# Down-projection slabs in another order, two banks for transposed queries, and later Hadamards for the second block

### What does this kernel compute?

```python
xn = layernorm(x)
q, k, v = layernorm(xn) @ Wq, ... @ Wkv      # 16 heads of 128, one shared k and v
s = layernorm(softmax(l2norm(q) @ l2norm(k).T * 16) @ v @ Wout)
a = act_quant(xn)                             # per token, absmax, 8 bits
gate, up = a @ ternary(w_gate).T, a @ ternary(w_up).T
z = act_quant(fwht(silu(gate) * up))          # Hadamard transform over the 8192 columns
g = silu(z @ ternary(w_down).T)
out = x + s * g
# ternary(w): scale = 1/mean|w|; clip(round(w*scale), -1, 1)/scale
```

### What does the change do?

- `OT` goes from 29 to 27: the sums of the down slabs are done in 27 iterations instead of 29, and the ternary work gets 35 iterations instead of 33.
- `ternary_slabs`: the six kept slabs and six loaded ones take turns (before, the six kept ones came in a row, right after the three of the ring). Behind them, resident and stored results take turns too (before: all resident ones first, then the stored ones). `ternary_count` gives two slabs to each iteration for the first 15 slabs, and spreads the other 41 evenly over what is left.
- `ring_loads` and `ring_holder`: a load is issued as soon as the item that held its ring place is used up.
- `q_transp` puts the transposed queries into `qtp` and `ktp` in turn, so it waits for the eviction of the step before the last one.
- Stage 2: in block 1 the Hadamards for block 2 (`second`) begin three half-steps later, and the late slabs' sign and compare stand behind more of block 0's evictions and maxima.

```diff
--- before.py
+++ after.py
@@ -23,7 +23,7 @@
 N1 = SL_A + SL_B + SL_C + SL_D
 KD = N1 - NSL
 ND = 64 - KD
-OT = 29
+OT = 27
 NKEEP, NRING = 6, 3
 VALUES_AT = ((), (), (0,), (1,), (2,), (3,), (4, 5), (6,), (7,), (8,), (9,), (10, 11), (12,), (13,), (14,), (15,))
 NW, NG, QG = 8, 8, 8
@@ -279,25 +279,43 @@
         def begin_stage(eng, k):
             eng.wait_ge(stage_end, 5 * k)
 
+        def ternary_count(x):
+            n = NRING + 2 * NKEEP
+            return 2 * x if 2 * x <= n else n + (NTER - n) * (2 * x - n) // (2 * (62 - OT) - n)
+
         def wd_items(oc):
             if oc < OT:
                 return range(ND * oc // OT, ND * (oc + 1) // OT)
             if OT < oc < 63:
-                return range(ND + NTER * (oc - OT - 1) // (62 - OT), ND + NTER * (oc - OT) // (62 - OT))
+                return range(ND + ternary_count(oc - OT - 1), ND + ternary_count(oc - OT))
             return range(0)
 
         sum_slabs = [*range(5, NRES), *range(28, ND), 24, 25, 26, 27, 0, 1, 2, 3, 4]
-        ternary_slabs = [24, 25, 26, 27, *range(NRES), *range(28, 8 * GLATE), *range(8 * GLATE + NLATE, AC)]
+        loaded = [*range(28, 8 * GLATE), *range(8 * GLATE + NLATE, AC)]
+        ternary_slabs = [24, 25, 26]
+        for pair in zip((27, 0, 1, 2, 3, 4), loaded):
+            ternary_slabs += pair
+        for pair in itertools.zip_longest(range(5, NRES), loaded[NKEEP:]):
+            ternary_slabs += [slab for slab in pair if slab is not None]
+        stored = [j for j in range(NTER) if ternary_slabs[j] >= NRES]
+        kept = {NRING + 2 * i: i for i in range(NKEEP)}
 
         def ring_place(n):
-            if n < ND - NKEEP:
-                return n
-            if ND <= n < ND + NRING:
-                return n - NKEEP - NRING
-            return n - NKEEP - NKEEP - NRING if n >= ND + NRING + NKEEP else -1
+            if n < ND:
+                return n if n < ND - NKEEP else -1
+            j = n - ND
+            if j < NRING:
+                return ND - NKEEP - NRING + j
+            return -1 if j in kept else ND - NKEEP + len([i for i in range(NRING, j) if i not in kept])
 
         def kept_place(n):
-            return n - ND + NKEEP if n < ND else n - ND - NRING
+            return n - ND + NKEEP if n < ND else kept[n - ND]
+
+        ring_items = [n for n in range(ND + NTER) if ring_place(n) >= 0]
+        ring_loads = [n for n in ring_items if not ND <= n < ND + NRING]
+
+        def ring_holder(n):
+            return max([i for i in ring_items if ring_place(i) == ring_place(n) - 3], default=-1)
 
         def wd_tile(n):
             return wdraw[:, ring_place(n) % 3, :] if ring_place(n) >= 0 else wdk[:, kept_place(n), :]
@@ -309,7 +327,7 @@
                 eng.wait_ge(ld_wk[kept_place(n)], 16)
 
         def stored_place(j):
-            return j if j < 4 else j - NRES if j >= 4 + NRES else -1
+            return stored.index(j) if j in stored else -1
 
 
         def slabs_a(i):
@@ -411,11 +429,11 @@
                 if r < 0:
                     sync.dma_start(out=wdk[:, kept_place(k), :], in_=WdT[sum_slabs[k]]).then_inc(ld_wk[kept_place(k)], 16)
                     return
-                if 0 <= r - 3 < ND - NKEEP - NRING:
-                    sync.wait_ge(wd_abs, r - 2)
-                elif r >= 3:
-                    held = r - 3 - (ND - NKEEP - NRING)
-                    sync.wait_ge(wd_q, (held if held < NRING else held + NKEEP) + 1)
+                held = ring_holder(k)
+                if held >= ND:
+                    sync.wait_ge(wd_q, held - ND + 1)
+                elif held >= 0:
+                    sync.wait_ge(wd_abs, held + 1)
                 sync.dma_start(out=wdraw[:, r % 3, :], in_=WdT[sum_slabs[k] if k < ND else ternary_slabs[k - ND]]
                                ).then_inc(ld_wd[r % 3], 16)
 
@@ -438,10 +456,9 @@
                         sync.dma_start(out=wd_scr[:, ternary_slabs[j], :], in_=wd8s[:, b, :]).then_inc(st_wd[b], 16)
                     if k + 2 < ND:
                         ldwd(k + 2)
-                    elif 1 <= j <= NRING:
-                        ldwd(k + NKEEP + NRING - 1)
-                    elif j > NKEEP + NRING and j + 2 < NTER:
-                        ldwd(k + 2)
+                    for n in ring_loads:
+                        if j >= 1 and ring_holder(n) == k - 1:
+                            ldwd(n)
                 if oc:
                     stz1(oc - 1)
             stz1(AC - 1)
@@ -567,10 +584,12 @@
 
             def q_transp(u):
                 tensor.wait_ge(q_n, u + 1)
-                if u:
-                    tensor.wait_ge(q_trev, u)
+                if u >= 2:
+                    tensor.wait_ge(q_trev, u - 1)
+                elif u:
+                    tensor.wait_ge(k_trev, TA)
                 for j in range(4):
-                    t = tensor.transpose(qtp[:, j * 128:(j + 1) * 128], qn[:, u % 3, j * 128:(j + 1) * 128], sid[:])
+                    t = tensor.transpose((qtp, ktp)[u % 2][:, j * 128:(j + 1) * 128], qn[:, u % 3, j * 128:(j + 1) * 128], sid[:])
                 t.then_inc(q_tr, 1)
 
             tensor.wait_ge(i_ai, TT)
@@ -732,7 +751,7 @@
             max_to_tokens(0)
             scale_to_rows(0)
             for w in range(NW):
-                late = 6 if w == 0 else 0
+                late = 6 if w == 0 else 3 if w == 1 else 0
                 if w + 1 < NW and late == 0:
                     second(w + 1, 0)
                 for s in range(2 * NG):
@@ -740,9 +759,9 @@
                     if w + 1 < NW:
                         if 0 <= s + 1 - late < NG:
                             second(w + 1, s + 1 - late)
-                        if s == (13 if w == 0 and late > 3 else 11 if w == 0 else 8):
+                        if s == 8 + late - late // 6:
                             max_to_tokens(w + 1)
-                        if s == (14 if w == 0 and late > 3 else 12 if w == 0 else 9):
+                        if s == 9 + late - late // 6:
                             scale_to_rows(w + 1)
 
         def vector_prog(vector):
@@ -963,7 +982,7 @@
                         s = stored_place(j)
                         if s >= 2:
                             vector.wait_ge(st_wd[s % 2], 16 * (s // 2))
-                        if 4 <= j <= NRING + NKEEP:
+                        if s < 0 and j <= 15:
                             vector.wait_ge(wd_q, j)
                         vector.scalar_tensor_tensor(wd8s[:, s % 2, :] if s >= 0 else wd8k[:, ternary_slabs[j], :], wd_tile(k),
                                                     thrB[:, 2:3], wdsg[:, j % 2, :], ALU.is_gt, ALU.min, saturate=False
@@ -1049,21 +1068,21 @@
             zmax(0, 0)
             zmax(0, 1)
             zmax(0, 2)
-            ternary_late(0)
             zmax(0, 3)
             zmax(0, 4)
-            ternary_late(1)
             zmax(0, 5)
             zmax(0, 6)
             zmax(0, 7)
+            ternary_late(0)
             scales(0)
             quant(0, 0)
             quant(0, 1)
+            ternary_late(1)
+            quant(0, 2)
             ternary_late(2)
-            quant(0, 2)
             quant(0, 3)
+            quant(0, 4)
             ternary_late(3)
-            quant(0, 4)
             quant(0, 5)
             ternary_late(4)
             quant(0, 6)
@@ -1160,7 +1179,7 @@
                 hg, tt = u // 8, u % 8
                 scalar.wait_ge(q_tr, u + 1)
                 scalar.copy(qhT[:, hg * 4:hg * 4 + 4, tt * 128:(tt + 1) * 128],
-                            qtp[:, 0:512].rearrange("p (h t) -> p h t", h=4)).then_inc(q_trev, 1)
+                            (qtp, ktp)[u % 2][:, 0:512].rearrange("p (h t) -> p h t", h=4)).then_inc(q_trev, 1)
 
             for u in range(32):
                 p = u % 2
@@ -1307,22 +1326,22 @@
 
             z_evict(0, 0)
             z_evict(0, 1)
-            sign_late(0)
             z_evict(0, 2)
             z_evict(0, 3)
-            sign_late(1)
             z_evict(0, 4)
             z_evict(0, 5)
+            sign_late(0)
             z_evict(0, 6)
-            sign_late(2)
             z_evict(0, 7)
+            sign_late(1)
             t_evict(0, 0)
             t_evict(0, 1)
+            sign_late(2)
+            t_evict(0, 2)
             sign_late(3)
-            t_evict(0, 2)
             t_evict(0, 3)
+            t_evict(0, 4)
             sign_late(4)
-            t_evict(0, 4)
             t_evict(0, 5)
             sign_late(5)
             t_evict(0, 6)
```

### What did one profiled run look like?

One profiled execution on the slowest core, in us unless ns is written; L12 is line 12 of the kernel. 1 busy time (PEld: TensorE's weight loads), 2 busy tenths in 40 slices (PEclk: granted clock), 3 DMA queues, 4 the chain that ended last, 5 costly groups with the idle time before them and its releaser, 6 DMA issues.

```text
span 2348.8 us, 32440 instructions; the slowest of 8 cores (2326.2 to 2348.8 us)
## 1 busy us (share of the span) xinstructions
PE 2059.0 (88%) x11204; PEld 1013.3 (43%) x11204; DVE 1496.1 (64%) x1448; ACT 1356.3 (58%) x1337; POOL 61.9 (3%) x119
## 2 busy tenths in 40 slices
PE   3546888999897999999999999989975989999995
PEld 2433435666543444444444444434431434444442
DVE  6855555666534666666668998777756665666640
ACT  5766559999864666666656766556544323333320
POOL 0000000000000000000000000000000011111010
PEclk8667999999999999999999999999986989999998
DMA  8998978999784898999968899999959534443311
GB/s 235 259 280 288 252 252 244 296 296 293 251 286 181 275 286 285 284 287 290 285 202 229 265 292 287 261 289 291 291 165 314 168 117 126 126 126 110 105 60 41
DMA packets 147839, 544.39 MB, mean 232 GB/s; under 512 B 11232, under 2 KB 76896, under 8 KB 95328
## 3 DMA queue, kind: packets, MB, share of 16 engines
q1 hardware_dynamic: 137264, 487.80, 66.7%
q0 software_dynamic: 10416, 54.53, 9.7%
HBM read 501.39 MB, written 58.72 MB: 238 GB/s over the span
## 4 chain that ended last, share of the span: by engine, by line
PE 62%; DMA 14%; DVE 9%; ACT 7%; issue 6%; SPq 1%; DVEq 0%; ACTq 0%; POOL 0%; POOLq 0%
PE pd L518 18%; PE pu L518 13%; PE pg L518 13%; DMA wdraw<-WdT 6%; PE pwo L518 5%; PE psS L518 4%; ACT attnU L1194 4%; PE pav L518 3%; DMA wraw<-WgT 3%; PE pzw L518 2%; PE pz L518 2%; DMA wraw<-WuT 1%; PE kvp L518 1%; DVE wd8s L968 1%; DMA xt<-x_own 1%
## 5 line engine op out<-in xcount | busy, mean ns | idle before, releaser
L518 PE MATMUL pg<-iaT,wt 128*128 128x512 bf16 x2048 | 454.8, 380 | 17.2 <-DVE wt L942 15.9
L518 PE MATMUL pu<-iaT,wt 128*128 128x512 bf16 x2048 | 460.4, 384 | 0.0
L942 DVE SCALAR_TENSOR_TENSOR wt<-wraw,thrB,wsg 128x2048 fp8e4<-128x2048 f32 x128 | 295.9, 2348 | 47.0 <-ACT wsg L1225 46.8
L518 PEld LDWEIGHTS pg<-iaT,wt 128*128 128x128 fp8e4 x2048 | 200.8, 98 | 260.6 <-issue 20.8
L518 PEld LDWEIGHTS pu<-iaT,wt 128*128 128x128 fp8e4 x2048 | 202.6, 99 | 248.4 <-issue 12.2
L1194 ACT ACTIVATE attnU<-psS,ksc 128x1024 bf16<-128x1024 f32 x256 | 263.3, 1113 | 9.6 <-PE psS L518 7.2
L1225 ACT ACTIVATE wsg<-wraw,thrB 128x2048 bf16<-128x2048 f32 x128 | 250.5, 1994 | 25.5 <-DMA wraw<-WuT 14.3
L518 PE MATMUL pd<-wd,y2T 128*128 128x512 fp8e4 x1024 | 226.4, 379 | 0.0
L1232 ACT CAST yhi<-yv 128x1024 bf16<-128x1024 f32 x64 | 66.9, 1045 | 225.5 <-DVE yv L998 225.5
L849 DVE TENSOR_REDUCE wabs<-wraw 128x1 f32<-128x2048 f32 x78 | 175.6, 2277 | 11.7 <-DMA wraw<-WuT 11.6
L518 PE MATMUL pd<-wd8k,y2T 128*128 128x512 fp8e4 x768 | 176.3, 386 | 7.2 <-ACT sil L1279 3.7
(11 more groups left out here) (149 smaller groups left out, 2304.6 us busy)
## 6 DMA issues: line engine op xcount, KB each, us to landing
wraw<-WgT SPq DMA_DIRECT2D x126, 1024.0 KB, 10.6
wraw<-WuT SPq DMA_DIRECT2D x126, 1024.0 KB, 11.5
wdraw<-WdT SPq DMA_DIRECT2D x85, 1024.0 KB, 12.6
z_scr<-z1st SPq DMA_DIRECT2D x64, 512.0 KB, 6.6
z1r<-z_scr SPq DMA_DIRECT2D x64, 512.0 KB, 4.6
wraw<-WdT SPq DMA_DIRECT2D x20, 1024.0 KB, 8.6
xt<-x_own SPq DMA_DIRECT2D x8, 1024.0 KB, 7.8
wq<-WqG POOLq DMA_DIRECT2D x4, 2048.0 KB, 21.0
```

The costliest lines, as they stand in the source:

```text
L518: return tensor.matmul(out, w, x, start=start, stop=stop, skip_group_check=skip)
L942: vector.scalar_tensor_tensor(wt[:, oc % 2, mi, :, :], wraw[:, sl, :], thrB[:, mi:mi + 1], wsg[:, mi, :], ALU.is_gt, ALU.min, saturate=Fal ...
```

### How long did it take before?

| | before |
|---|---|
| the runs | 2351.64, 2455.05, 2527.79 us (median 2455.05) |
| the profiled execution | 2350.35 us, span of its slowest core 2348.8 us |
| TensorE busy in matmuls | 2059.0 us (88% of the span) |
| VectorE, ScalarE busy | 1496.1 us (64%), 1356.3 us (58%) |
| DMA | 544.39 MB, 232 GB/s over the span |
| mean granted TensorE clock | 0.943 (core 7) |
| chain that ended last | TensorE 62%, DMA 14%, VectorE 9%, ScalarE 7%, issue 6% |

### What did the forecast say?

The prediction took stage 1 as bound by TensorE up to about 1352 us and by DMA after it. Gains of 20 + 13 + 9 + 5 = 47 us off 2350 gave 2304 us, 2268 to 2338 in 8 of 10 cases.

### Faster or slower?

New time over old: 0.9929, so faster.

The changed kernel is faster by 0.7%: the ratio to the kernel before is 0.9929, 95% interval 0.9910 to 0.9947. On 2349 us (the median of before in the same comparison) that is 16.7 us, from 12.5 to 21. Executions in which one die ran at a lower granted clock are left out of every ratio here. The profiled execution took 2329.5 us, the span of its slowest core 2327.9 us against 2348.8.

What follows compares the result with a forecast made beforehand.

Steps and rivals of the forecast that it cites:

- three waits on TensorE: Waits in the query stretch, at stage 2's start and in block 1, claimed to shorten by 13, 9 and 5 us.
- Stage 1, forecast 20 us less: Stage 1: spreading the same loads gives back about 20 us of about 42 lost; some 18 stay lost.
- VectorE at two slabs per iteration: First seven ternary iterations in stage 1: two slabs put VectorE at about 14 of 14.7 us, charged 4 us.
- The query stretch, forecast 13 us less: Query stretch: a second bank takes away up to 20.2 us of waits; ScalarE and slab loads take some back, so 13.
- The opening of stage 2, forecast 9 us less: Stage 2's start: waits of 10.02 and 6.66 us behind a late slab's sign shorten by about 9 us.
- Block 1, forecast 5 us less: Stage 2, block 1: the 9.29 us wait shortens by about 5, since later Hadamards also delay block 2's quantization.

Runs made afterwards that it cites:

- stage 1 part alone: Kernel before with only the 27 iterations of sums, the new slab order and the ring loads changed: ratio 0.9932 (0.9909 to 0.9955), about 16 us.
- two banks alone: Kernel before with only transposed queries put into qtp and ktp in turn: ratio 0.9979 (0.9964 to 0.9995), about 5 us.
- stage 2 part alone: Kernel before with only late slabs behind block 0's evictions and block 1's Hadamards three half-steps later: ratio 1.0004 (0.9973 to 1.0035).

### Why was the prediction wrong?

The main cause of the measured outcome is the better spread of the down-slab work in stage 1: two more iterations for making the down slabs ternary once their threshold is known (it needs the sum over all slabs first), and loads that begin as soon as it is known. Before, the 56 down slabs past the threshold began with kept ones, so for 147 us the DMA engines were busy 0.80; then 1.7 slabs per iteration had to be loaded, the share stood at 1.01 with 283 GB/s, and the slowest core's TensorE lost 38 us behind the threshold. With the stage 1 part alone put into the kernel before, the ratio was 0.9932 (0.9909 to 0.9955), the same within the intervals as the whole change's 0.9929 (0.9910 to 0.9947), and stage 1 fell from 983 to 959 us. The forecast was 46 us and the result 16.7, mainly because the other 27 us of the forecast were three waits on TensorE counted as time to be won (13, 9 and 5 us), which gave 4, 4 and -3.

**Stage 1, forecast 20 us less: measured 19.3, the mechanism right and the size partly luck.** The forecast took 42 us of loss, read from the slowest core, left 18 of them for lack of DMA throughput, and charged 4 for VectorE. With three quarters of the late down-slab traffic taken out of the changed kernel, stage 1 fell by another 12.8 us and the iterations after the one with the threshold took 14.7 us, so transfers were indeed what remained. But in the median over the cores these iterations had lost 31.9 us before, not 42, and lost 13.4 after, not 22; both were 9 to 10 us too high, and their difference came out. About 10 us more are lost in both kernels in the first iteration, in the one with the threshold and at the end, which the change leaves alone. The larger part of the gain is the two iterations more: with 29 iterations of sums put back and the new order kept, stage 1 took 975.5 us, between 983.3 and 964.0.

**VectorE at two slabs per iteration, forecast to cost 4 us: by itself nothing.** With the late loads cut to a quarter, VectorE was busy 66.34 of 73 us in the iterations with two slabs, and none of them was longer than 14.7 us. With the full loads, cores differ: the eight iterations behind the threshold lost nothing on three cores and up to 6.0 us on core 6, whose thirty-second and thirty-third distance were 18.1 and 17.5 us. In its chain of waits (start, us, what):

```profile
1204.46 2.35 DVE wd8s L987
...
1208.54 0.02 SPq L424
1208.56 0.03 issue
1208.59 4.77 SPq L425
...
1213.44 16.29 DMA wraw<-WuT
...
1231.78 2.00 ACT wdsg L1279
...
1234.31 1.23 DVE gs L1004
...
1235.68 9.07 PE pg L535 x28
```

The queue on SyncE waits until VectorE has finished a ternary slab, to store it, then issues the next loads together; the issue of the gate slab alone takes 4.77 us (L425), and the up slab takes 16.29 us to land. TensorE's gate chain follows from there. So the long piece is the load, and it starts behind a slab of VectorE's; how the 6 us divide between the two was not tested.

**The query stretch, forecast 13 us less: mis-sized, 4 to 5.** The forecast took the 20.2 us that TensorE waited until ScalarE had emptied the one bank of transposed queries, and left 7 of them. The two banks alone gave 5 us (ratio 0.9979), and 16.0 us of waits were left. The eviction is late because of what stands ahead of it, and not only because of the bank. In the timeline of the changed kernel, core 6:

```profile
294.80 2.29 DVE L868 TENSOR_REDUCE wabs<-wraw 128x1 f32<-128x2048 f32 x1 [2.96 <-DMA wraw<-WgT]
297.00 0.68 DVE L876 TENSOR_REDUCE qss<-qsq 128x4 f32<-128x512 f32 x1
297.83 0.30 ACT L1195 ACTIVATE qsd<-qss,epsB 128x4 f32<-128x4 f32 x1 [6.23 <-DVE qss L876]
298.03 1.90 ACT L1129 ACTIVATE dumpB<-wraw 128x2048 bf16<-128x2048 f32 x1
...
299.92 0.56 ACT L1181 COPY qhT<-ktp 128x512 bf16<-128x512 bf16 x1
...
300.63 0.59 PE L592 MATMUL ktp<-sid,qn 128*128 128x128 bf16 x4 [3.80 <-ACT qhT L1181]
```

VectorE's slab sum waits 2.96 us for its slab and takes 2.29; the sum of squares comes behind it; ScalarE, 6.23 us idle, then does its own slab sum of 1.90 us; and only then comes the eviction, with TensorE 3.80 us idle. A second bank lets TensorE run one step further ahead, and the slab sums catch it there. In the same stretch the kernel before had DMA shares of 0.99 to 1.02 from 253 to 313 us, so there was little room for the slabs to come sooner. This is read from one wait in the trace; no run left the slab sums out.

**The opening of stage 2, forecast 9 us less: mis-sized, 4.** The step said that TensorE's waits of 10.02 and 6.66 us behind ScalarE's sign of a late slab would shorten. They did, to nothing and 4.07 us, but the forecast did not ask what the sign itself waited for. In the kernel before it was the load of the late slab, in the waits view of core 7 from 1755 to 1806 us:

```profile
ACT wsl L1306 <- DMA wdr<-WdT: 8.5, 1, 8.5
```

The z1 loads had been hidden behind that wait. TensorE now waits 12.85 us for them, mostly because they share the DMA engines with the first late slabs: with the late slabs sent after the z1 loads that sum fell to 4.4 us, and the opening still grew to 46.6 us, since ScalarE then stood 18.3 us for the late slab. The Trainium skill says in "DMA: Bandwidth & Descriptors", section "Issuing engines are not separate DMA queues", that DMAs run on the same 16 engines and interleave whichever engine issued them. The trace agrees: z1 is issued by SyncE and the late slabs by GpSimd, and the waits for the first fell when the second were held back.

**Block 1, forecast 5 us less: wrong, the down projection took 2.7 us more.** In block 1 the Hadamards for block 2 were put three half-steps later, to take away TensorE's wait of 9.29 us for an eviction. The wait went away. But block 2's maxima and scales come three half-steps later too, and in ScalarE's program the silu of block 1 stands behind all eight copies of block 2's quantized values (y2T), of which the first waits 12.29 us for VectorE and the other seven 0.78 us each. On core 6 of the changed kernel:

```profile
1915.22 1.15 ACT L1310 ACTIVATE y2T<-z,nmag 128x1024 bf16<-128x1024 f32 x1 [12.29 <-DVE z L1054]
...
1928.73 1.15 ACT L1310 ACTIVATE y2T<-z,nmag 128x1024 bf16<-128x1024 f32 x1 [0.78 <-DVE z L1054]
1929.78 2.40 ACT L1298 ACTIVATE sil<-pd,s2md 128x512 f32<-128x512 f32 x4
```

So TensorE waits 6.43 us at the start of block 2, where it had not waited, 4.55 instead of 3.69 us at the start of block 1, and 3.64 us in block 0. Over the whole down projection its waits after the first matmul sum to 11.7 to 14.7 us on the cores before and 14.2 to 16.1 after. The first 16 matmuls behind the 6.43 us wait also took 5.49 us, against 3.62 before. The forecast named the delay of block 2's quantization, but charged it with 4 of the 9.29 us. The stage 2 part alone gave a ratio of 1.0004 (0.9973 to 1.0035): 4.5 us won in the opening, 2.9 lost after it.

The forecast missed by 29 us. Some 22 of them are the query stretch (9), the opening (5) and block 1 (8), where a wait on TensorE was taken for time to be won without asking what the engine or the transfer behind it was busy with. The rest is mostly that the medians over the cores of one pair of executions fell by 23 us and the timed slowest core by 16.7; no run says why. The gains of the stage 1 part and of the two banks alone, 16 and 5 us, sum to 21, at the edge of the interval of the whole (12.5 to 21), so whether they fully add is not settled.

### What carries over to other kernels?

Spread the loads over the whole time that may carry them, before any waits are tuned: idle DMA share in one stretch and a share of 1.01 in the next is a gain that can be estimated beforehand from bytes per iteration over the measured GB/s. Here the sum came out (20 and 19.3 us) although its terms did not, so read the loss from the median core as well as from the slowest, and take out first what no load causes. The length of a wait on TensorE is an upper bound: before counting it, find what its releaser was doing, and whether a transfer that lands just behind it would be the next wait. In an engine's in-order program, a filler that depends on a transfer (here the sign of a late slab) passes the transfer's lateness on to all that stands behind it.

### What did the runs show of the hardware that was not expected?

A DMA share near 1 need not cost anything. In the changed kernel's stretch from 906 to 1126 us the share was 1.00 to 1.01 with 288 to 296 GB/s, and the distances between gate chains were 14.7 us; from 1494 to 1641 us the share was 0.97 to 0.99 with 283 GB/s, and TensorE lost time. The trace does not say which transfers made the difference; the stores of ternary slabs and VectorE's pass over each loaded down slab come only in the later stretch.

In the query stretch, TensorE's granted clock in 20 us windows was 0.99 or 1.00 from 213 to 353 us before, and in the changed kernel 0.83 in the window that holds the 3.80 us wait and 0.80 in the one that holds the 4.55 us wait. Around the first of them matmuls went from 3.62 us for a group of 16 to 3.19 us for a group of 7, that is from 0.23 to 0.46 us each, and the granted clock from 300 to 304 us was 0.50: the two levels of 2.4 and 1.2 GHz. Over 212 to 352 us the clock was 0.98 to 1.00 on the eight cores before, and 0.94 to 0.96 both in the changed kernel and with the two banks alone. So fewer but longer waits gave back part of what the second bank won.
